# Transposed query projections, paired half-height score products and shorter register reads in an attention and expert kernel

### What does this kernel compute?

```python
kv_c = kv @ W_kvc;  q_c = q @ W_dq                      # q = layernorm(x), kv = ctx
scores = (q_nope . k_nope + rope(q_c @ W_qr) . rope(kv_c @ W_kr)) * scale
good = (k_ids <= seg) & (k_ids >= seg - 8)              # one mask for all heads
attn = softmax(where(good, scores, -1e30))
x = x + (attn @ v) @ W_o
h = layernorm(x);  top_w, top_idx = top_k(softmax(h @ W_router), 8)   # top_w normalised to sum 1
x = x + sum over the 8 experts of top_w * (silu(h @ W_gate) * (h @ W_up)) @ W_down
```

### Which lines change?

Queries come out of the projection already transposed (head and feature on partitions, tokens in columns): the latent half of two heads in one product, the rope half in two, one with the weights as they are and one with their halves swapped (a second copy that the host lays beside the first). The rope is then two products with transposed tables and one sum that writes the score operand itself. Keys lie twice on the partitions, and the scores of two heads are two 64-row products, whose outputs go to two banks. The four query transposes are gone. The context comes transposed from the host. The mask of all batches is made once, ahead of the turns. The expert numbers are read into registers four at a time, behind the gate and up products. Some steps are put elsewhere within a turn.

```diff
+        apart = early[:, 13312:13312 + NB * P]...; mask = wgu[:, NE - 4:NE]... (bf16, NB x P)
-        pQ, pT, pE, pS, pZ, pR, pY, pM = (pb(n) for n in (...))
+        pST = es.enter_context(nc.psum_tensor("pST", [P, 2 * 512], F32))
+        pS, pT = pST[:, 0:512], pST[:, 512:1024]
+        lat2 = pQ[:, 2 * P:4 * P]...; rot2 = pZ[:, :].rearrange("p (j k c) -> p j k c", j=2, k=2)
+        s4 = pST[...]   # p j k c: j is the bank and the half, k the pair
+        z2 = pQ[:, 0:2 * P]...
 # SyncE
-            (wq[:, :, LAT:P], w_qr)
+            (wq[:, 1:3, :], w_qr)        # rope weights and their swapped copy
+            ... wgu[:, MASK_AT:NE] is loaded after the last scores
 # GpSimd, step
-                    nc.gpsimd.tensor_tensor(qs[:, gg % 2, :, LAT:P], ropet[:, 0], ropet[:, 1], ALU.add)
+                    nc.gpsimd.tensor_tensor(qT[:, gg % 2, 1], ropet[:, gg % 2, 0], ropet[:, gg % 2, 1], ALU.add)
 # ScalarE, step
+                if cur := group(b, g, 0):      # first in the turn
+                    nc.scalar.activation(qT[:, gg % 2, 0], lat2, ACT.Copy)          # q_lat
-                    nc.scalar.activation(qs[:, gg % 2, :, 0:LAT], q4[:, :, 0:LAT], ACT.Copy)
-                    nc.scalar.activation(qT[:, gg % 2], t4, ACT.Copy)               # qT_ev
+                ... qc_ev and k_ev now ahead of eT_ev
 # VectorE, before the turns
+            V.tensor_tensor(apart, kidx, segmid, ALU.subtract)      # 128 x 2048
+            V.tensor_tensor(apart, apart, apart, ALU.mult)
+            V.tensor_scalar(mask, apart, (0.5 * LOOKBACK + 0.5) ** 2, None, ALU.is_gt)
 # VectorE, step
+                if cur := group(b, g, 0):      # first in the turn, ahead of the normalisation
+                    dve.wait_ge(S["q_mm"][gg], after(b, d))
+                    V.tensor_tensor(ropet[:, gg % 2, 0], rot2[:, 0], cosT, ALU.mult)
+                    V.tensor_tensor(ropet[:, gg % 2, 1], rot2[:, 1], sinT, ALU.mult)
                 if cur := group(b, g, 2):
                     ... reciprocal, normalisation
-                if cur := group(b, g, 0):
-                    ... three rope products
+                if cur := group(b, g, 1):
+                    ... tensor_reduce min (was further down)
-                if g == 0 and live(b, 0):
-                    ... bias: two tensor_scalar and an add
 # TensorE, step, in order
+                if cur := group(b, g, 0):
+                    for k in range(2):
+                        for j in range(2):
+                            T.matmul(rot2[:, j, k, :], wq[:, 1 + j, cols], qcT, start=True, stop=True)
                 if cur := group(b, g, 3):
                     ... z
                 if cur := group(b, g, 0):
-                    T.matmul(pQ[:, :], qcT, wq[:, gg * GH:gg * GH + GH, :]..., start=True, stop=True)  # q_mm
+                    for k in range(2):
+                        last = T.matmul(lat2[:, k, :], wq[:, 0, cols], qcT, start=True, stop=True)
+                    last.then_inc(S["q_mm"][gg], 1)
+                if g == 3 and live(b, 1):
+                    ... qk_mm of the next batch (was behind the probabilities' transposes)
                 if cur := group(b, g, 1):
-                    pe.wait_ge(S["qT_ev"][gg], after(b, d))
+                    pe.wait_ge(S["q_lat"][gg], after(b, d))
+                    pe.wait_ge(S["rope_set"][gg], after(b, d))
-                    T.matmul(pS[:, :], identb[:, :], bias..., start=True, stop=True)
-                    for a in range(GH):
-                        last = T.matmul(s4[:, a, :], qT[:, gg % 2, a, :], kT, start=False, stop=True)
+                    for j in range(2):
+                        T.matmul(s4[:, j], identb[:, :], mask[:, batch]..., start=True, stop=True)
+                    for k in range(2):
+                        for m in range(2):
+                            for j in range(2):
+                                half = slice(j * LAT, j * LAT + LAT)
+                                last = T.matmul(s4[:, j, k, :], qT[half, gg % 2, m, k, :], kT[half, m, :],
+                                                start=False, stop=True)
                 ... kT (two transposes instead of one), eT, y
-                if cur := group(b, g, 0):
-                    pe.wait_ge(S["q_lat"][gg], after(b, d))
-                    pe.wait_ge(S["rope_set"][gg], after(b, d))
-                    for a in range(GH):
-                        last = T.transpose(t4[:, a, :], qs[:, gg % 2, a, :], ident)
                 transpose_inputs: two transposes of x, those of ctx gone
 # TensorE, expert tiles
                 if j == 0:
-                    held["expert"] = entries(pe, 0, n * UNROLL, UNROLL + 2, NE - 1)
+                    fetch(n, 0)      # held[q] = entries(pe, 0, n * UNROLL + (q + 1) * QUAD, QUAD, NE - 1)
                 ... transposes of tile j + 1, gate and up of tile j
+                if j == 0 and not early_tile(n, -1):
+                    fetch(n, -1)
+                if j % QUAD == QUAD - 1 and j < UNROLL - 1:
+                    fetch(n, j // QUAD + 1)
```

More of the change, by code:

```diff
@@ L36 @@
 UNROLL = 16
+QUAD = 4
 NT = -(-((NTOK * TOPK - NE) // P + NE) // UNROLL) * UNROLL
@@ L120, in build @@
         wkr = early[0:LAT, 12800:12800 + ROT]
+        apart = early[:, 13312:13312 + NB * P].rearrange("p (b c) -> p b c", b=NB)
+        MASK_AT = NE - 4
+        mask = wgu[:, MASK_AT:NE, :, :].rearrange("p e k f -> p (e k f)")[:, 0:NB * P // 2].bitcast(BF16).rearrange("p (b c) -> p b c", b=NB)
         gathered = [early[:, h * TOPK * D:(h + 1) * TOPK * D] for h in range(12)] + \
@@ L183, in build @@
         tmap = sb("tmap", [P, 10, 2])
-        tabi = sb("tabi", [1, 2, NT + 4], I32)
+        tabi = sb("tabi", [1, 2, NT + QUAD], I32)
         xt = sb("xt", [P, XB, ROW])
@@ L194, in build @@
         idt = sb("idt", [P, XB], I32)
-        pQ, pT, pE, pS, pZ, pR, pY, pM = (pb(n) for n in ("pQ", "pT", "pE", "pS", "pZ", "pR", "pY", "pM"))
-        q4 = pQ[:, :].rearrange("p (h c) -> p h c", h=GH)
-        t4 = pT[:, :].rearrange("p (h c) -> p h c", h=GH)
+        pST = es.enter_context(nc.psum_tensor("pST", [P, 2 * 512], F32))
+        pS, pT = pST[:, 0:512], pST[:, 512:1024]
+        pQ, pE, pZ, pR, pY, pM = (pb(n) for n in ("pQ", "pE", "pZ", "pR", "pY", "pM"))
+        lat2 = pQ[:, 2 * P:4 * P].rearrange("p (k c) -> p k c", k=2)
+        rot2 = pZ[:, :].rearrange("p (j k c) -> p j k c", j=2, k=2)
         e4 = pE[:, :].rearrange("p (h c) -> p h c", h=GH)
-        s4 = pS[:, :].rearrange("p (h c) -> p h c", h=GH)
-        z2 = pZ[:, 0:2 * P].rearrange("p (k c) -> p k c", k=2)
+        s4 = pST[:, :].rearrange("p (j x) -> p j x", j=2)[:, :, 0:2 * P].rearrange("p j (k c) -> p j k c", k=2)
+        z2 = pQ[:, 0:2 * P].rearrange("p (k c) -> p k c", k=2)
         m4 = pM[:, :].rearrange("p (k c) -> p k c", k=4)
@@ L225, in build @@
             s_(n)
-        for n in ("q_mm q_lat ropeb rope_set qT_mm qT_ev s_mm min_set exp_set rs_set norm_set eT_mm eT_ev z_mm zT_ev").split():
+        for n in ("q_mm q_lat ropeb rope_set s_mm min_set exp_set rs_set norm_set eT_mm eT_ev z_mm zT_ev").split():
             S[n] = [sem(f"{n}{i}") for i in range(NG)]
-        for tile_stage, group_stage in (("xtT_mm", "qT_mm"), ("xtT_ev", "qT_ev"), ("gu_mm", "s_mm"), ("silu_set", "exp_set"),
+        for tile_stage, group_stage in (("xtT_mm", "q_mm"), ("xtT_ev", "q_lat"), ("gu_mm", "s_mm"), ("silu_set", "exp_set"),
                                         ("hid_set", "norm_set"), ("hT_mm", "eT_mm"), ("hT_ev", "eT_ev"), ("dn_mm", "z_mm"),
@@ L339, in _ @@
             sp.dma_start(xall[:, 0, :], x[0]).then_inc(S["ld_x0"], 16)
-            sp.dma_start(ctxb, ctx[0]).then_inc(S["ld_ctx"], 16)
+            sp.dma_start(ctxT, ctx[0]).then_inc(S["ld_ctx"], 16)
             for dst, src in ((wukT, w_uk_t), (wuqT, w_uq_t), (wkvcT, w_kvc_t), (wkr, w_kr)):
                 sp.dma_start(dst, src).then_inc(S["ld_w1"], 16)
-            for dst, src in ((wdq, w_dq), (wk[:, :, 0:LAT], w_kvc), (wq[:, :, LAT:P], w_qr), (wrt[:, :, :], w_router)):
+            for dst, src in ((wdq, w_dq), (wk[:, :, 0:LAT], w_kvc), (wq[:, 1:3, :], w_qr), (wrt[:, :, :], w_router)):
                 sp.dma_start(dst, src).then_inc(S["ld_w2"], 16)
@@ L350, in step @@
                 first = isinstance(b, int) and b == -1 and g == 2
-                if g == 1 and live(b, 1):
-                    need(sp, S["inT_mm"], at(b, 1))
-                    sp.dma_start(ctxb, ctx[bass.ds(at(b, 1), 1), :, :].rearrange("b t d -> (b t) d")).then_inc(S["ld_ctx"], 16)
+                if g == 0 and live(b, 1) and live(b, 0):
+                    sp.wait_ge(S["qk_mm"], after(b, 0))
+                    sp.dma_start(ctxT, ctx[bass.ds(at(b, 1), 1)].rearrange("b p k t -> p (b k) t")).then_inc(S["ld_ctx"], 16)
                 if first:
@@ L381, in step @@
                         sp.wait_ge(S["fold2_mm"], FOLDS)
```

(128 more changed lines are left out.)

52 lines of the change are left out of this document (25 added, 27 removed).

### Where does the old version spend its time?

The page is one execution under the profiler, slowest core; times in us unless marked ns, Lnnn a source line. Parts: engine busy times, 40 slices in busy tenths (PEclk is TensorE's granted clock), DMA queues, the critical chain, the costliest instruction groups (busy, mean ns, idle before and its releaser), DMA issues. The chain is left out here.

```text
span 801.7 us, 14857 instructions
## 1 busy us (share of the span) xinstructions
PE 673.4 (84%) x3995; PEld 525.2 (66%) x3996; DVE 473.0 (59%) x1602; ACT 389.2 (49%) x1451; POOL 410.3 (51%) x435
## 2 busy tenths in 40 slices
PE   4899989889888988888832499999999999999575
PEld 4466656656666656666521488888889788888364
DVE  0664876677767777778756155444445454555175
ACT  1465656565655656655610255555555555555000
POOL 1221356655555665555657266666666566666200
PEclk9998999999999999999965699999999999999798
DMA  9999322222222212222428555555565455542498
GB/s 286 238 197 186 101 86 92 71 87 85 80 81 95 92 59 92 79 85 79 128 70 243 144 156 172 148 151 153 152 166 161 138 157 158 152 106 62 193 423 327
DMA packets 67382, 114.91 MB, mean 143 GB/s; under 512 B 13699, under 2 KB 53083, under 8 KB 64992
## 3 DMA queue, kind: packets, MB, share of 16 engines
q1 hardware_dynamic: 52000, 80.90, 37.1%
q0 software_dynamic: 15360, 33.74, 11.4%
HBM read 70.20 MB, written 52.76 MB: 153 GB/s over the span
## 5 line engine op out<-in xcount | busy, mean ns | idle before, releaser
L513 POOL DMA_INDIRECT parts<-scratch,idt x192 | 187.9, 979 | 117.5 <-issue 77.2
L460 POOL DMA_INDIRECT rows<-wdn,slots x120 | 118.2, 985 | 41.9 <-issue 32.8
L847 DVE TENSOR_SCALAR idt<-xt,skip 128x1 int32<-128x1 f32 x192 | 41.1, 214 | 154.3 <-ACT act_ L604 154.2
L481 POOL TENSOR_TENSOR wdn<-wdn 128x256 f32<-128x256 f32 x64 | 46.9, 733 | 143.3 <-DVE wdn L700 142.7
L576 ACT ACTIVATE wdn<-pS,wdn 128x128 f32<-128x128 f32 x256 | 90.1, 373 | 0.0
L1050 PE MATMUL pE<-wgu,xtT 128*128 x384 | 79.9, 331 | 0.0
L944 PEld LDWEIGHTS pS<-wdn 128*128 128x128 f32 x512 | 69.0, 196 | 15.2 <-issue 11.3
L1050 PE MATMUL pS<-wgu,xtT 128*128 x384 | 78.9, 328 | 0.0
L929 PE MATMUL pQ<-wdn 96*128 96x512 f32 x128 | 74.6, 666 | 0.4 <-ACT wdn L569 0.4
L944 PE MATMUL pS<-wdn 128*128 128x128 f32 x512 | 69.0, 279 | 0.0
L998 PE MATMUL pY<-wdn 128*128 128x256 f32 x256 | 67.6, 387 | 0.3 <-ACT wdn L547 0.3
(11 more groups left out here) (192 smaller groups left out, 1431.9 us busy)
## 6 DMA issues: line engine op xcount, KB each, us to landing
xt<-rows SPq DMA_DIRECT2D x192, 129.0 KB, 2.3
wgu<-in_w_gu SPq DMA_DIRECT2D x16, 768.0 KB, 4.2
wgu<-parts SPq DMA_DIRECT2D x12, 1024.0 KB, 17.7
rows<-xt SPq DMA_DIRECT2D x8, 1032.0 KB, 13.6
wdn<-parts SPq DMA_DIRECT2D x4, 1024.0 KB, 29.1
parts<-scratch,idt POOLq DMA_INDIRECT x192
wdn<-in_ctx SPq DMA_DIRECT2D x16, 128.0 KB, 2.0
wgu<-in_w_o SPq DMA_DIRECT2D x1, 2048.0 KB, 9.8
```

The lines of the kernel that those rows point to most:

```text
L460: nc.gpsimd.indirect_dma_start(rows.ap(), bass.IndirectOffsetOnAxis(ap=slots[:, a, k:k + 1], axis=0), outrow[a][:, k, :], None).then_inc(S ...
L481: nc.gpsimd.tensor_tensor(qs[:, gg % 2, :, LAT:P], ropet[:, 0], ropet[:, 1], ALU.add).then_inc(S["rope_set"][gg], 1)
L513: nc.gpsimd.indirect_dma_start(parts.ap(), bass.IndirectOffsetOnAxis(ap=idt[:, t % XB:t % XB + 1], axis=0), yt[:, p, :], None, bounds_chec ...
L847: V.tensor_scalar(idt[:, t % XB:t % XB + 1], xt[:, t % XB, IDC:IDC + 1], skipr[:, bass.ds(n * UNROLL + t, 1)], None, ALU.add)
```

### How fast was the old version?

| what | value |
|---|---|
| time, median of 3 (lowest to highest) | 801.54 us (800.37 to 801.94) |
| the profiled execution's own time / its span | 803.62 us / 801.7 us |
| TensorE, weight load busy over the span | 673.4 us (84%), 525.2 us (66%) |
| VectorE, ScalarE, GpSimd busy over the span | 473.0, 389.2, 410.3 us |
| attention turns, 36 to 425 us: TensorE, VectorE, ScalarE busy | 334.70, 276.70, 226.75 of 389 us |
| expert tiles, 450 to 770 us: TensorE, VectorE, ScalarE busy | 291.84, 155.42, 153.96 of 320 us |
| one rope product of 256 columns on VectorE, one normalisation of 512 | 0.42 us, 0.69 us |
| granted TensorE clock, mean | 0.955 |

### Faster or slower?

Slower: a run takes 6.0% more time than it did.

The changed kernel takes 850.14 us (median of 8 runs, 848.05 to 853.16) against 801.86 us (800.37 to 803.08, 8 runs) before: a ratio of 1.060, 95% interval 1.058 to 1.062, so 48.3 us slower. The profiled execution took 850.95 us and its span is 849.0 us.

A forecast was written before the change was run, and what follows sets the result against it. TensorE was taken to set the pace in attention, running nearly without a break. Attention about 7 us less, expert reads 12 less and start loads 1 more gave 18 us less: 783 us, range 763 to 802.

The forecast's parts named there:

- the price of the wait for VectorE's normalisation: Attention stage, TensorE: this wait, 11.5 us in 320, should grow by 13 us as rope products go ahead of the normalisation.
- Attention gains about 7 us: Attention stage: net of query products, transposes, paired scores, GpSimd's wait and VectorE's wait, about 7 us less.
- The query products: Attention, TensorE: six products of 128 columns replace projection and query transposes, 1.31 us for 1.49 per group, 11 us less.
- The paired score products over 64 rows: Attention, TensorE: row halves overlap, sixteen passes in 1.16 us instead of 0.87, 19 us more over 64 groups.
- The forecast's main way to come out slower: Attention scores: 64-row pairs run one after another, 37 us more, VectorE's wait absorbing some 13; about 807 us; slower given 0.13.
- The wait for GpSimd's sum: Attention, TensorE: the transposes' wait for GpSimd's rope sum, 21.3 us in 320, ends; about 26 us less over 389.
- The expert numbers by fours: Expert stage: register reads placed behind four matmuls hide all but about 2 of 14.8 us of wait, 12 us less.
- The larger loads at the start: Start of the kernel: larger loads cost about 1 us more.
- The two context transposes less in each batch, and the one key transpose more: Attention, each batch: two context transposes go and one key transpose comes, about 2 us less.

### Why was the prediction wrong?

The forecast was 783 us with a range of 763 to 802, faster by 18 us. The kernel became 48 us slower: 850.1 us. The step that failed is the price of the wait for VectorE's normalisation: 13 us more were put, and it rose by 41 us, with a loss of clock on top.

The main cause is the place to which VectorE's two rope products were moved: ahead of the normalisation of the probabilities. With this one move undone the changed kernel takes 791.5 us, 58.6 us less. The place costs in three ways:

- It puts GpSimd's sum of the rope products exactly beside the normalisation. The normalisation then takes 1.24 us (the median of 64) instead of 0.69. With the sum held back until the normalisation is done, and every order kept, the kernel takes 812.4 us, 37.8 us less. This is the larger share. The Trainium skill, on the page "SBUF — State Buffer", section "Who interferes with whom", says that a VectorE instruction with two inputs in the on-chip memory contends with a GpSimd instruction that reads that memory. The traces agree: 0.69 us alone, 1.24 us beside a sum that itself kept its 0.72 us.
- It makes the normalisation wait for TensorE's latent product, with which it has nothing to do. VectorE idled 117.8 us ahead of the rope products. With the sum held back and the place kept, TensorE still waits 28.5 us for the normalisation; with the rope products put back, 10.3 us. The times of these two kernels, 812.4 and 791.5 us, differ by 20.9 us.
- These waits bring the lower granted clock. In the first turn of a batch TensorE waits 0.87 and about 1.6 to 1.8 us, and in the products behind them the clock falls to 0.50; it is back about 4 us after the waits. This happens in each of 13 batches. With idle products in those waits, the clock stayed at 1.00 and the kernel took 829.2 us, 20.9 us less, or 1.6 us for each of these batches. This share lies within the two above, not beside them: with the sum held back the clock falls behind the same place in 6 batches, with the rope products put back in 3. By an estimate from these figures, seven falls less are worth some 11 us of the 37.8 that holding the sum back saved.

Step by step:

- "Attention gains about 7 us" failed, and in it the term for VectorE's wait, which was put at 13 us more. The direction and the reason (rope products ahead of the normalisation, and behind three products of TensorE) were right; the size was not. Over the attention turns the wait rose from 12.0 to 53.3 us and that for the keys from 4.2 to 11.2, 48 us in place of 13. The overlap with GpSimd was not seen, though the diff shows it: the second rope product releases the sum, and the next instruction but one on VectorE is the normalisation. The loss of clock was not in the forecast's sum at all.
- The query products were to take 1.31 us a turn in place of 1.49. They take 1.54, 0.99 for the rope and 0.55 for the latent half. The pace was taken from a product with 256 columns a pass, and twelve passes of 128 columns over 96 rows came out 0.02 us slower each. Over 64 turns that is 15 us (0.23 us each): where 11 us were to be gained, 3 were lost.
- The paired score products over 64 rows were to overlap: 1.16 us for sixteen passes, and 1.74 if they ran one after another. They took 1.09 us in the traces, from their first start to the start of what follows without a wait, 0.20 us more than before: 13 us over 64 turns, where 19 were put. This step held. The forecast's main way to come out slower, at 807 us, was laid on these pairs, and so named the wrong danger.
- The mask, now two products, takes 0.31 us where one took 0.22; it was in no term, 6 us over 64 turns. With the queries and the scores, TensorE's own products are 0.34 us a turn longer than before, 22 us in all.
- The wait for GpSimd's sum vanished as forecast. It was put at 26 us, scaled up from a part of the stage to the whole; in the whole stage it was 21.3, so this term was 5 us too large.
- The expert numbers by fours were to bring 12 us. Alone in the kernel before they brought 15.0, and in the trace of the changed kernel the experts take 14.8 us less. This step was right in kind and low by 3 us.
- The larger loads at the start were put at 1 us; TensorE's first query product starts 0.5 us later (20.71 against 20.20). The two context transposes less in each batch, and the one key transpose more, were put at 2 us; by the starts in one batch they give about 0.2 us, 3 us over the batches.

What stays open: with the rope products put back, the attention turns still end 3 us later than before, though the wait for GpSimd's sum is gone. By the rows of that kernel, TensorE's products are 22 us longer and it waits 9.9 us more for the keys (14.1 against 4.2), against 23 us of other waits saved and 3 us of transposes: some 6 us, near the 3 measured. The keys may come late because the next batch's query and key products now stand ahead of the scores. In the turn looked at, VectorE waits 1.43 us for the scores ahead of its minimum and its long routing step, and 0.29 us before the change. That order was not tried by itself.

### What carries over to other kernels?

When a diff moves work of one engine ahead of other work in the same turn, look at what the moved work waits for: everything behind it inherits that wait. Look next at what it releases on another engine, and whether that falls beside the critical instruction when both read the on-chip memory (here 1.24 us instead of 0.69); one more wait on the engine that has time (here GpSimd) took away most of the loss. A change of several parts should be priced part by part: here one part was worth 15 us and stood unharmed beside a loss of 62.5.

### What was not expected of the hardware?

- A VectorE product of 512 columns with both operands in the on-chip memory takes 0.692 us (median of 64) when GpSimd's sum of 256 columns is held back, and 1.235 us (median of 64) in the changed kernel, beside that sum; the sum keeps its 0.72 us. The minimum over the same number of columns, read from the product banks, took 0.68 to 0.69 us in the mean in every kernel, also where GpSimd's sum ran beside it, in the kernel with the rope products put back.
- A copy of 64 columns on VectorE takes 0.18 us (median of 16 before the change), and took 1.44 us when it started 0.5 us into a GpSimd copy of 2,048 columns that ends 1.39 us after that start. These are the rows, VectorE's and GpSimd's timelines of the changed kernel:

```profile
311.26 1.44 DVE L729 COPY wdn<-wdn 128x64 f32<-128x64 f32 x1
```

```profile
310.76 1.89 POOL L481 COPY wdn<-xrow 128x2048 f32<-128x2048 f32 x1 [0.70 <-DMA rows<-wdn,slots]
```

- Waits as short as 0.87 and 1.58 us, with two transposes between them, were followed by a granted clock of 0.50 in TensorE's next products. The waits alone do not decide it: with the sum held back they were 0.94 and 1.25 us in batch after batch, and the output product behind them took 0.86 us in some batches and about 1.5 us in six of 13.
- Eighteen register reads at the head of a loop of 16 tiles held TensorE up for 17.0 us in twelve refills; the reads of four, all but the first of a turn behind gate and up products, held it up for 0.3 us in all.
